# Single-head attention: half of the gather and the norm one step earlier, the projection split, the output rows a step later

**Profiler page.** How to read it: one execution, slowest core, us unless ns; L and a number is a source line. 1 busy time by engine, 2 the same in 40 slices (tenths; PEclk the granted TensorE clock), 3 DMA queues, 4 the chain that set the end, 5 groups by cost and what they waited for, 6 DMA issues and landing times. The chain is left out here.

```text
span 3482.4 us, 66256 instructions
## 1 busy us (share of the span) xinstructions
PE 2745.8 (79%) x16020; PEld 2110.6 (61%) x16021; DVE 2264.1 (65%) x7276; ACT 1747.6 (50%) x4775; POOL 1400.5 (40%) x1757
## 2 busy tenths in 40 slices
PE   4777777775996555996888888887788888888878
PEld 2555555555996444996555555554566666666655
DVE  4667776776453554454555555545888988889864
ACT  3565565563332212332555545531566767777742
POOL 2212222221333441332677766741544545545521
PEclk7777776775898775897788888898888989989989
DMA  3000000000111011111000000010000000000000
GB/s 119 1 1 1 1 1 1 1 1 25 35 47 41 25 23 27 39 47 47 5 10 7 6 6 6 7 62 0 1 0 1 1 0 1 0 1 1 0 1 24
DMA packets 52681, 54.38 MB, mean 16 GB/s; under 512 B 9970, under 2 KB 44498, under 8 KB 51828
## 3 DMA queue, kind: packets, MB, share of 16 engines
q1 hardware_dynamic: 43252, 33.39, 3.0%
q0 software_dynamic: 9216, 18.89, 2.5%
HBM read 36.53 MB, written 15.73 MB: 15 GB/s over the span
## 5 line engine op out<-in xcount | busy, mean ns | idle before, releaser
L1912 POOL TENSOR_SCALAR grp_e<-grp_e,grp_inverse 128x256 f32<-128x256 f32 (+1 forms) x512 | 382.2, 766 | 164.5 <-DVE grp_inverse L2130 164.0
L2031 ACT ACTIVATE grp_e<-grp_s_all,grp_low 128x256 f32<-128x256 f32 (+1 forms) x512 | 229.4, 449 | 255.1 <-DVE grp_low L2110 245.7
L667 POOL DMA_INDIRECT moe_row<-tokens,moe_source x148 | 148.6, 1004 | 390.8 <-PE moe_ps_n L698 252.0
L2110 DVE CUSTOM_DVE_ANT_0 grp_s_all<-grp_ps_s,grp_table 128x256 f32<-128x256 f32 (+1 forms) x512 | 171.8, 355 | 103.7 <-PE grp_ps_s L1963 83.8
L2448 POOL TENSOR_TENSOR spec_dT<-spec_xT_a 128x255 f32<-128x255 f32 x64 | 72.1, 1127 | 398.4 <-ACT spec_xT_a L2601 379.3
L1125 PE MATMUL mix_ps_t<-ident,mix_p_all 128*128 128x128 f32 x384 | 113.3, 354 | 111.0 <-DVE mix_p_all L1393 110.8
L765 DVE TENSOR_TENSOR moe_hiddenT<-moe_silu,moe_ps_b 128x512 f32<-128x512 f32 x146 | 100.4, 688 | 152.8 <-PE moe_ps_b L706 140.6
L1218 ACT ACTIVATE mix_p_all<-mix_s_all,mix_low_all 128x128 f32<-128x128 f32 (+1 forms) x265 | 119.5, 451 | 152.1 <-DVE mix_low_all L1334 151.4
L1963 PE MATMUL grp_ps_s<-grp_xT,grp_qT 64*128 64x256 f32 (+1 forms) x1024 | 173.0, 420 | 28.6 <-DVE grp_low L2110 27.8
L1103 PE MATMUL mix_ps_s<-mix_kx,mix_qT 128*128 128x144 f32 (+1 forms) x532 | 184.7, 441 | 9.3 <-ACT mix_qT L1212 8.6
L1151 PEld LDWEIGHTS mix_ps_o<-mix_v,mix_pT 128*128 128x128 f32 x768 | 143.9, 242 | 60.5 <-ACT mix_pT L1245 45.4
(11 more groups left out here) (379 smaller groups left out, 8084.4 us busy)
## 6 DMA issues: line engine op xcount, KB each, us to landing
slots_out<-moe_out SPq DMA_DIRECT2D x144, 64.0 KB, 1.5
moe_w<-in_moe_w SPq DMA_DIRECT2D x2, 2048.0 KB, 10.4
tokens<-moe_xn SPq DMA_DIRECT2D x16, 256.0 KB, 2.3
moe_row<-tokens,moe_source POOLq DMA_INDIRECT x148, 2.6
out<-x SPq DMA_DIRECT2D x1, 2048.0 KB, 8.7
one_found<-slots_out,one_slot_now POOLq DMA_INDIRECT x76
grp_found<-slots_out,grp_slot_now POOLq DMA_INDIRECT x64
spec_fc_w<-in_d_fc_w SPq DMA_DIRECT2D x1, 1024.0 KB
```

What stands on the lines that cost most here:

```text
L667: pool.indirect_dma_start(row[:, j % 2, :], None, tokens.rearrange("t p d -> (t p) d"), bass.IndirectOffsetOnAxis(source[:, j:j + 1], 0)). ...
L1912: pool.tensor_scalar(e[:, t, h, 0:keys(t)], e[:, t, h, 0:keys(t)], inverse[:, t, h:h + 1], None, ALU.mult).then_inc(shared.sem, 1)
L2031: act.activation(e[:, t, h, 0:keys(t)], s_all[:, h % 4, 0:keys(t)], ACT.Exp, bias=low[:, t, h:h + 1], scale=-1.0, accum_out=total[:, t, h: ...
L2110: dve.tensor_tensor_reduce(s_all[:, h % 4, 0:keys(t)], ps_s[score_bank(t, h // 2, fronted)][h % 2][:, 0:keys(t)], table[:, h, P * t:P * t ...
```

**Timings so far.**

- median of 3 runs: 3458.01 us (3444.9 to 3471.41)
- the profiled execution, its own time: 3484.19 us
- its span in the profile: 3482.4 us
- mean granted clock of TensorE over the span: 0.826
- first and last gather of this stage: 1111.0 and 1310.6 us
- busy over the span: PE, DVE, ACT, POOL: 79%, 65%, 50%, 40%
- granted clock from 1137 to 1298 us: 0.76

**Task.**

```python
def _L0_ffn_ref(x, gate_w, w1, w2, w3):
    ...
    sel = jnp.take_along_axis(expert_outs, expert_indices[:, :, None], axis=1)
    out = jnp.einsum('tai,ta->ti', sel, expert_weights)
...
def _L0_attn_b_ref(x, Wq, bq, Wk, bk, Wv, bv, Wo, bo):
    ...
    Q = jnp.einsum('bsd,hd->bsh', x, Wq) + bq
    K = jnp.einsum('bsd,hd->bsh', x, Wk) + bk
    V = jnp.einsum('bsd,hd->bsh', x, Wv) + bv
    scores = jnp.einsum('bqh,bkh->bqk', Q, K)
    causal = jnp.tril(jnp.ones((S, S), dtype=bool))
    scores = jnp.where(causal, scores, -jnp.inf)
    scale = jnp.float32(HEAD_DIM) ** (-0.5)
    attn = jax.nn.softmax(scores * scale, axis=-1)
    out = jnp.einsum('bqk,bkh->bqh', attn, V)
    return jnp.einsum('bsh,dh->bsd', out, Wo) + bo
...
    x = x + _L0_ffn_ref(_layernorm(x, axis=-1), ...)
    x = x + _L0_attn_b_ref(_layernorm(x, axis=-1), ...)
    x = x + _L0_ffn_ref(_layernorm(x, axis=-1), ...)
```

**Modification.** The gather of a sequence is asked for and issued one step earlier, one tile's two transfers before POOL's norm and the other tile's after it. The norm is one step further ahead too. PE begins a step with the scores, projects from an `xT` that was made in the step before, and waits for the biases of q and k apart from that of v. DVE adds the bias of v and the output rows in the following step. One more sequence is prepared ahead of the loop, and DVE's first two steps stand outside of its loop.

```diff
@@ -798,11 +798,11 @@
             dve.wait_ge(*self.gathered.done(c - 2, u))
         dve.tensor_copy(self.slot_now[:, u, :, :], self.slot[:, bass.ts(c, ST), :]).then_inc(self.asked.sem, 1)
 
-    def gather(self, pool, c, u):
+    def gather(self, pool, c, u, tiles=range(ST)):
         pool.wait_ge(self.asked.sem, self.asked.at(c, 1))
         pool.wait_ge(self.summed.sem, self.summed.at(c - 2, 2 * ST))
         pool.sem_inc(self.turns, 1)
-        for t in range(ST):
+        for t in tiles:
             for r in range(2):
                 pool.indirect_dma_start(self.found[:, u, t, r, :], None, self.rows,
                                         bass.IndirectOffsetOnAxis(self.slot_now[:, u, t, r:r + 1], 0)
@@ -1514,7 +1514,7 @@
                     sp.dma_start(to[:], w[of]).then_inc(loaded, 16)
                 sp.wait_ge(loaded, 16 * len(pieces))
 
-        combine = Combine(nc, ctx, "one", x, SEQS + 3, *results)
+        combine = Combine(nc, ctx, "one", x, SEQS + 4, *results)
         block = ctx.main_block(nc)
 
         BLOCKS = ((0, 0), (1, 0), (1, 1))
@@ -1527,10 +1527,13 @@
             norm.on_pool(pool, 0)
             norm.on_pool(pool, 1)
             combine.gather(pool, 2, 0)
+            norm.on_pool(pool, 2)
+            combine.gather(pool, 3, 1)
 
             def body(c, u):
-                norm.on_pool(pool, c + 2)
-                combine.gather(pool, c + 3, 1 - u)
+                combine.gather(pool, c + 4, u, (0,))
+                norm.on_pool(pool, c + 3)
+                combine.gather(pool, c + 4, u, (1,))
 
             pairs(pool, body)
             combine.finish(pool)
@@ -1543,15 +1546,16 @@
 
             def project(c, u):
                 pe.wait_ge(norm.xT_done.sem, norm.xT_done.at(c, 1))
-                pe.wait_ge(biased.sem, biased.at(c - 1, 3))
+                pe.wait_ge(biased.sem, biased.at(c - 1, 2))
                 pe.matmul(ps_qk[:, 0, :], wq[:], norm.xT[:, u, :], start=True, stop=True)
                 pe.matmul(ps_qk[:, 1, :], wk[:], norm.xT[:, u, :], start=True, stop=True).then_inc(proj_mm.sem, 1)
+                pe.wait_ge(biased.sem, biased.at(c - 1, 3))
                 for t in range(ST):
                     last = pe.matmul(ps_v[:, t, :], norm.xT[:, u, t * P:(t + 1) * P], wv[:], start=True, stop=True)
                 last.then_inc(proj_mm.sem, 1)
 
             def scores(c, u):
-                pe.wait_ge(biased.sem, biased.at(c, 3))
+                pe.wait_ge(biased.sem, biased.at(c, 2))
                 for t in range(ST):
                     pe.wait_ge(least.sem, least.at(c - 1, t + 1))
                     pe.matmul(ps_s[t][:, 0:(t + 1) * P], qT[:, u, t * P:(t + 1) * P], kT[:, u, 0:(t + 1) * P],
@@ -1582,14 +1586,15 @@
                 norm.on_tensor(pe, c)
                 project(c, c)
             scores(0, 0)
+            norm.on_tensor(pe, 2)
 
             def body(c, u):
+                scores(c + 1, 1 - u)
                 turn_e(c, u)
-                scores(c + 1, 1 - u)
+                project(c + 2, u)
                 sum_values(c, u)
-                norm.on_tensor(pe, c + 2)
+                norm.on_tensor(pe, c + 3)
                 project_rows(c)
-                project(c + 2, u)
 
             pairs(pe, body)
 
@@ -1612,16 +1617,17 @@
             normal(0, 0)
             normal(1, 1)
             weigh(0, 0)
+            normal(2, 0)
 
             def body(c, u):
+                weigh(c + 1, 1 - u)
                 act.wait_ge(e_tr.sem, e_tr.at(c, 1))
                 act.wait_ge(o_mm.sem, o_mm.at(c - 1, 1))
                 act.activation(eT[:], ps_t[:], ACT.Copy).then_inc(e_ev.sem, 1)
-                weigh(c + 1, 1 - u)
                 act.wait_ge(o_mm.sem, o_mm.at(c, 1))
                 act.wait_ge(y_mm.sem, y_mm.at(c - 1, 1))
                 act.activation(oT[:], ps_o[:], ACT.Copy).then_inc(o_ev.sem, 1)
-                normal(c + 2, u)
+                normal(c + 3, 1 - u)
 
             pairs(act, body)
 
@@ -1640,10 +1646,11 @@
 
             def project(c, u):
                 dve.wait_ge(proj_mm.sem, proj_mm.at(c, 1))
-
                 dve.tensor_scalar(qT[:, u, :], ps_qk[:, 0, :], bq[:, 0:1], -(float(HD) ** -0.5), ALU.add,
                                   ALU.mult).then_inc(biased.sem, 1)
                 dve.tensor_scalar(kT[:, u, :], ps_qk[:, 1, :], bk[:, 0:1], None, ALU.add).then_inc(biased.sem, 1)
+
+            def project_values(c, u):
                 dve.wait_ge(proj_mm.sem, proj_mm.at(c, 2))
                 dve.tensor_tensor(v[:, u, :, :], ps_v[:], bv[:].unsqueeze(1).to_broadcast([P, ST, HD]),
                                   ALU.add).then_inc(biased.sem, 1)
@@ -1665,6 +1672,12 @@
                     dve.scalar_tensor_tensor(x[:, c * ST + t, :], ps_y[:, t, :], inverse[:, t:t + 1],
                                              x[:, c * ST + t, :], ALU.mult, ALU.add).then_inc(added.sem, 1)
 
+            def average(c, u):
+                dve.wait_ge(exped.sem, exped.at(c, ST))
+                dve.reciprocal(inverse[:], total[:, u, :]).then_inc(inverted.sem, 1)
+                dve.tensor_tensor(x[:, bass.ts(c, ST), :], x[:, bass.ts(c, ST), :],
+                                  bo[:].unsqueeze(1).to_broadcast([P, ST, D]), ALU.add).then_inc(added.sem, 1)
+
             combine.ask(dve, 0, 0)
             combine.ask(dve, 1, 1)
             for c in range(2):
@@ -1673,22 +1686,28 @@
                 if c == 0:
                     combine.ask(dve, 2, 0)
                 project(c, c)
+                if c == 0:
+                    project_values(0, 0)
+            combine.ask(dve, 3, 1)
             mask(0)
-
-            def body(c, u):
-                combine.ask(dve, c + 3, 1 - u)
-                statistics(c + 2, u)
+            statistics(2, 0)
+            norm.on_vector_scale(dve, 2)
+
+            def body(c, u, first=False):
+                combine.ask(dve, c + 4, u)
                 mask(c + 1)
-                norm.on_vector_scale(dve, c + 2)
-                dve.wait_ge(exped.sem, exped.at(c, ST))
-                dve.reciprocal(inverse[:], total[:, u, :]).then_inc(inverted.sem, 1)
-
-                dve.tensor_tensor(x[:, bass.ts(c, ST), :], x[:, bass.ts(c, ST), :],
-                                  bo[:].unsqueeze(1).to_broadcast([P, ST, D]), ALU.add).then_inc(added.sem, 1)
-                add_rows(c)
+                if not first:
+                    add_rows(c - 1)
+                project_values(c + 1, 1 - u)
+                statistics(c + 3, 1 - u)
+                average(c, u)
                 project(c + 2, u)
-
-            pairs(dve, body)
+                norm.on_vector_scale(dve, c + 3)
+
+            body(0, 0, first=True)
+            body(1, 1)
+            pairs(dve, lambda c, u: body(c + 2, u), SEQS - 2)
+            add_rows(SEQS - 1)
 
         ctx.clear(nc)
 
@@ -2886,7 +2905,7 @@
                        Alternating(gather_sems, 16 * 2 * ST, ahead=0, used=gathers))
             if n == 0:
                 single_attention(nc, x, ident, a, results)
-                gathers = [(SEQS + 4) // 2, (SEQS + 3) // 2]
+                gathers = [(SEQS + 4) // 2] * 2
             else:
                 experts.close()
                 grouped_attention(nc, x, ident, a, results)
```

**Predicted.** It took a 10.61 us gather ring through POOL and DVE to bound the attention loop, then a path of 8.8 us; 15 x 1.8 = 27 us less about 9 of fill, net 18 of 3458, gave 3440 us, range 3422 to 3460.

**Outcome.** The kernel now needs 1.0% less time.

In 11 runs the kernel after took 3428.24 us in the median (3401.02 to 3449.28), the kernel before 3455.91 us (3443.08 to 3476.29): ratio 0.9898, 95% interval 0.9872 to 0.9924. A later set of 10 runs of the same kernel gave 3428.31 us against 3457.28 us, ratio 0.9932 (0.9897 to 0.9967). The change is about 30 us, nearly one per cent.

A forecast was written before the change was run, and what follows sets the result against it.

The forecast's parts named there:

- the ring of gather, sum, statistics and norm: Single-head attention loop: POOL's four gathers 4.86, landing 1.67, DVE's work until POOL's next issue 4.08, 10.61 us a step.
- The new step: Attention loop after the change: gather ring closes in about 8.2 us, another path binds at 8.6, taken as 8.8.
- its turn over PE: DVE's scaled rows to PE's transposes, output projection and first scores, which the next mask needs: 1.9 us a step.
- 5.7 us of work: DVE's own busy time per step of the attention loop, 85.54 / 15.
- 1.0 of pauses: Estimated DVE idle time kept per step, out of 2.3 us left besides waits for gathers and output projection.
- the way to a slower kernel: DVE's waits in turn for PE cost 2.5 us more per step: loop step 11.3 us, time about 3478 us.
- The fill: Ahead of the loop: a third sequence's statistics and norm, its successor's gather not hidden, costing about 9 us.
- 15 x 1.8 = 27 us: Saving over the attention loop: 15 steps, each 1.8 us shorter.
- 18 were forecast: Net saving in us: 27 off the loop less about 9 for the deeper pipeline, 0.5% of 3458.

**Why the prediction found the step and missed the size.**

The main cause of the measured outcome: half of each sequence's gather is issued a step earlier, ahead of POOL's norm, and so it no longer stands in the ring of gather, sum, statistics and norm that set the step of the loop. With that split put alone into the kernel before, the program took 3424.23 us against 3457.28, ratio 0.9929; the whole change gave 0.9932 beside the same runs (3428.31 us), and with the whole change but for the split it took 3467.13 us. The clock that TensorE was granted is no rival here: middle steps of the kernel before took 10.65 to 10.76 us at a granted clock of 0.84 and 10.62 to 10.78 us at 0.68.

Below, a step runs from one sequence's statistics on DVE to the next one's, and the stage from the first sum of gathered rows to the first statistics of the layer behind it. The last sequences of the loop are padding: tiles of zeros, for which every partition gathers row 0, with weight zero.

**What bound the loop: right.** The prediction read a ring of 10.61 us from the trace: 4.86 us in which POOL issues four gathers, 1.67 us until DVE can add, 4.08 us until POOL issues again. In the middle steps of before DVE waited for the gathers in every step, 1.5 us each. Putting the four issues back behind the norm, with the rest of the change kept, gave steps of 10.72 us.

**The new step: right, its terms less so.** It said that the ring would close in 8.2 us and that DVE's own work, with its turn over PE (transposes, output projection, scores), would bind then: 5.7 us of work, 1.0 of pauses and 1.9 for the turn, rounded up from 8.6 to 8.8. The middle steps took 8.51 us in the mean, with 5.64 us of work, 1.5 of wait for the scores (DVE copies its slots during the turn) and 1.4 of everything else, so two misses of 0.4 us cancelled. That the 15 steps together come to 8.77 is luck: the last three take 9.77, for a reason that the prediction did not have. That the turn over PE could cost 2.5 us more per step, the way to a slower kernel, did not come true.

**The fill: too cheap.** The deeper pipeline was to cost 9 us. The extra step took 11.08 us, and 0.3 us came back in the steps ahead of it: 10.8 us.

**What came off the loop: the step that failed.** "15 x 1.8 = 27 us" took one step of before for all fifteen. They take 165.29 us from the third sequence's statistics to the last, 11.02 each: 13 steps of 10.70 us, and two at the end of 12.95 and 13.20, in which DVE waits 3.73 and 3.96 us for gathers. So 15 x (11.02 - 8.77) = 33.8 us came off. And the way from the last statistics to the next stage, for which the prediction had no term, became 3.1 us shorter (16.70 us instead of 19.77). With 10.8 us for the fill that is 26.1 us in the stage, where 18 were forecast.

The two long steps are those whose gathers belong to the padding; with the padding's slots pointed at real rows, these steps of before took 10.61 and 10.79 us, the way from the last statistics to the next stage 17.39 us, and the stage 200.13 us instead of 206.77. So the padding cost the kernel before 6.6 us, and the prediction did not look at the loop's end. In the kernel after about half of that lateness is hidden: its last three steps take 9.84, 9.55 and 9.93 us, 1.3 more than a middle step, and with the whole gather behind the norm again they took 13.1 to 13.2, 2.4 more.

The lateness doesn't show on POOL's own rows. In the timeline of the kernel before, the last issue for the last sum, and that sum:

```profile
1297.49 0.95 POOL L807 DMA_INDIRECT one_found<-slots_out,one_slot_now  x1 [0.30 <-issue]
...
1302.61 0.35 DVE L818 SCALAR_TENSOR_TENSOR x<-one_found,share,x 128x128 f32 x1 [3.96 <-DMA one_found<-slots_out,one_slot_now]
```

The four issues of the late gathers take 0.95 to 1.07 us each, as others do; the last of them ended at 1298.44 us and DVE began its sum at 1302.61, 4.17 us later, where an ordinary one needs 1.67. The Trainium skill, page "Perfetto Trace Analysis", section "DMA Instruction — SWDGE (GPSIMD)", says that the interval of such an instruction ends when its descriptors have been generated and not when the data have moved; this trace agrees, with 0.95 us of issue in front of 1.67 as in front of 4.17 us of landing.

**What the rest of the change brings.** The prediction gave no price to the split by itself. Set against the split alone, the new order and the third sequence ahead of the loop make the middle step 0.7 us shorter (8.51 us against 9.23), but need one more interval of statistics; in sum the stage is 2.4 to 3.3 us longer with them (179.79 and 180.67 us against 177.37). In the timed runs the two can't be told apart: 0.9929 and 0.9932 of before, in one set.

**From the stage to the runs.** The timed runs put the gain at 27.7 us by the medians and 35 by the ratio (0.0102 x 3455.91) in the first set, at 29.0 and 24 in the second, where the stage gives 26 to 27. Subtracting each kernel's stage from its mean leaves 3244.8 to 3251.2 us, and the kernel after lies lowest in its first set and not in its second (3249.3 us, where before has 3248.8). So what the first set shows beyond the stage did not come again; where in the program it arose is not known.

**What to carry to other kernels.**

Write the ring that sets a loop's period as a sum (issue, landing, use, next issue), and first move out of it what needs no result of the ring; here half of one call, moved ahead of another, did it. Judge the rest of a reordering against that small edit: a deeper pipeline pays one more step, and a loop of 16 steps gives that back only if it saves more than a sixteenth of a step each time. Read the last steps of a loop as well as the middle ones before multiplying, and look at what the padding makes the DMA engines do.

**What the runs showed of the hardware.**

- A gather whose 128 partitions all read one and the same row (row 0) lands 2.5 us later than one of different rows (4.17 against 1.67 us after its last issue), and over two steps with such gathers the DMA engines are busy for 0.32 of the time instead of 0.09, with fewer bytes per second (20 GB/s against 25). Different rows for the same padding took this away (0.09 and 25 GB/s again).
- In the loop after, TensorE's speed changes from step to step, and the step with it. From 1201.94 to 1204.58 us the granted clock is 0.50 (its level of 1.2 GHz), after 3.38 us in which PE stood idle: the four matmuls of the output projection take 1.06 us, DVE waits 1.96 us for the scores, and the step takes 8.81 us. From 1210.66 to 1212.81 us the granted clock is 1.00 (2.4 GHz), after 2.60 us of idle PE: 0.63, 1.02 and 8.15 us. The middle steps of before, whose ring runs over POOL, the transfers and DVE, took 10.6 to 10.8 us at a granted clock of 0.68 as at 0.84.
